# A planned decoder kernel: products of constants in planned TensorE gaps, a shorter chain for the mixing weight, another rule for the order

### Which function is being tuned?

```python
# layer 0, mixing: upper-triangular weight, zero below the diagonal
i, j = jnp.arange(S)[:, None], jnp.arange(S)[None, :]
e  = jnp.where(j >= i, j - i, 0)
Wr = jnp.where(j >= i, weight[0][:, None] * dv0 ** e, 0)
Wc = jnp.where(j >= i, weight[1][None, :] * dv1 ** e, 0)
x  = layernorm(x + (jnp.einsum('bes,st->bet', x, Wr + Wc) + bias))
...
# layer 0, experts: out += where(expert == e, (silu(xs @ gate[e]) * (xs @ up[e])) @ down[e], 0)
...
```

### Which lines change?

The identity and the block of ones get a load group of their own ahead of the loads of the mixing weight, and the loads of the opening change their order and queue. The chain that makes the mixing weight has fewer, wider instructions. Its block below the diagonal, which is zero, is neither made nor multiplied. The planner may pass over the part that could start first for a more urgent one that starts within a `PATIENCE` (0.30 us on TensorE, 0.15 us on the other engines), and starts from urgencies shaken with a seed. The 36 `warm` parts go; in their place, every planned idle place of TensorE of 0.8 us or more behind 9 us gets one with 512-column products of constants, for 70% of the place's length, in a bank that is free by the plan before the place begins.

```diff
-KEEP_WARM = 36
+QUEUED = 3
...
+    PATIENCE = {"PE": 30, "ACT": 15, "DVE": 15, "POOL": 15, "SP": 0}
...
+        shake = np.random.default_rng(seed).normal(0, 0.3, len(self.parts))
+        urgency, best = {k: v[3] + float(d) for (k, v), d in zip(self.parts.items(), shake)}, None
...
+    def keep_warm(self, least, share, start):
...
+        for k in self.order["PE"]:
+            at, idle = self.starts[k], self.starts[k] - busy
+            if idle >= least and busy >= start:
...
+                if free:
+                    _, b, freed = min(free, key=lambda f: f[0])
+                    w = ("warm", 0, sum(o[0] == "warm" for o in order))
+                    self.parts[w] = ("PE", 22 * max(1, int(share * idle / 22)), [], 0, 1, w)
+                    self.banks[w], self.room[w] = [b], [freed]
+                    order.append(w)
+            order.append(k)
+            busy = at + self.parts[k][1]
+        self.order["PE"] = order
...
-                    score = (at, urgency[k])
-                    if found is None or score < found[0]:
-                        found = (score, k, at)
...
+                if some:
+                    last = min(some)[0] + self.PATIENCE.get(e, 0)
+                    at, urgent, k = min((s for s in some if s[0] <= last), key=lambda s: (s[1], s[0]))
...
-    p.settle(8, 60)
+    p.settle(8, 37, 38)
+    p.keep_warm(80, 0.7, 900)
...
+    def ld_id(u, g):
+        for name in k.first:
+            load(kc[name], K[name][0], dma["id"])
+
     def ld_mix(u, g):
-        for name in k.first:
-            load(kc[name], K[name][0], dma["mix"])
...
     def turn(u, n):
         B = lane(u)
         if u < NB and n == 0:
-            pe.wait_ge(dma["mix"], 16 * 7)
+            pe.wait_ge(dma["id"], 16 * 2)
...
-                    for c in range(C):
-                        mm3(o, cut(B.xT, ALL, c, rows), cut(k.w_mix, ALL, c, ALL), c == 0, False)
+                    mm3(o, cut(B.xT, ALL, 0, rows), cut(k.w_mix, ALL, slice(0, S)), True, False)
+                    mm3(o[:, P:S], cut(B.xT, ALL, 1, rows), cut(k.w_mix, ALL, slice(S, S + P)), False, False)
...
     def warm(u, n):
-        pe.wait_ge(dma["const"], 16 * k.n_const)
+        pe.wait_ge(dma["id"], 16 * 2)
         b = bank("warm", 0, n)
-        for m in range(2):
-            last = mm(b[:, 0:D], kc["identity_bf"], kc["causal_rows"], start=True, stop=True)
-        last.then_inc(says("warm"), 1)
+        for m in range(k.plan.parts[("warm", 0, n)][1] // 22):
+            mm(b[:, 0:4 * P].rearrange("p (n q) -> p n q", n=4), kc["all_ones"], kc["all_ones"].unsqueeze(1).broadcast_to([P, 4, P]), start=True, stop=True)
...
     def pm_w(u, g):
         dve.wait_ge(*done("pm_mm", 0))
         b = bank("pm_mm", 0)
...
-        V.tensor_tensor(pre.wcol, pre.wcol, pre.power[0][:, 1, :], ALU.mult)
+        dve.wait_ge(dma["mix"], 16 * 5)
+        V.tensor_tensor(pre.wcol, pre.wcol, pre.power[:, 0, 1, :], ALU.mult)
         dve.step(V.tensor_tensor(pre.wrow, pre.wrow, b[:, S:2 * S], ALU.mult))
-        for c in range(C):
-            last = V.tensor_scalar(pre.pw[1][:, c, :], pre.wrow, pre.power[1][:, 1, c:c + 1], None, ALU.mult)
...
+        blocks = [(slice(0, S), slice(0, S)), (slice(S, S + P), slice(P, S))]
+        for c, (own, cols) in enumerate(blocks):
+            last = V.tensor_scalar(pre.pw[1][:, own], pre.wrow[:, cols], pre.power[:, 1, 1, c:c + 1], None, ALU.mult)
...
```

### Where does the old version spend its time?

One profiled execution on the slowest core, in us unless ns is written; L12 is line 12 of the kernel. 1 busy time (PEld: TensorE's weight loads), 2 busy tenths in 40 slices (PEclk: granted clock), 3 DMA queues, 4 the chain that ended last, 5 costly groups with the idle time before them and its releaser, 6 DMA issues. The chain is left out here.

```text
span 651.9 us, 14593 instructions
## 1 busy us (share of the span) xinstructions
PE 570.5 (88%) x5377; PEld 449.9 (69%) x5377; DVE 478.0 (73%) x1289; ACT 384.9 (59%) x826; POOL 374.7 (57%) x469
## 2 busy tenths in 40 slices
PE   3798989988779798886978999999888989999995
PEld 3576667777667455554446889877767768888885
DVE  2875746868678988775878867678888598676675
ACT  2467666866665555551854655657557455555673
POOL 3356362745756166677998743564567344325796
PEclk9798999999878999998989999999999899999998
DMA  8714220410256344436111000011001100000001
GB/s 227 257 42 122 71 79 17 130 52 17 72 157 178 114 130 120 124 113 195 51 31 33 18 2 2 2 32 35 1 2 34 33 1 2 1 1 3 2 1 65
DMA packets 50418, 41.85 MB, mean 64 GB/s; under 512 B 15514, under 2 KB 48924, under 8 KB 50332
## 3 DMA queue, kind: packets, MB, share of 16 engines
q1 hardware_dynamic: 45580, 34.59, 17.9%
q0 software_dynamic: 1536, 4.20, 2.0%
q10 hardware_dynamic: 3232, 2.13, 1.1%
HBM read 31.59 MB, written 10.35 MB: 64 GB/s over the span
## 5 line engine op out<-in xcount | busy, mean ns | idle before, releaser
L1790 DVE TENSOR_TENSOR first<-bank,first 128x512 f16<-128x512 f32 (+3 forms) x141 | 75.6, 556 | 19.2 <-ACT first L1625 11.6
L1044 PE MATMUL bank<-c_identity,first 128*128 128x128 f32 (+2 forms) x353 | 59.9, 285 | 15.4 <-DMA wide<-in_L_attn_weight 9.3
L2263 POOL TENSOR_TENSOR first<-first 128x512 f16<-128x512 f32 x44 | 50.8, 1158 | 31.6 <-ACT first L1677 29.1
L1037 PE MATMUL bank<-wide,first 128*128 128x256 f16 (+3 forms) x199 | 55.5, 288 | 11.4 <-DVE first L1790 5.8
L1044 PEld LDWEIGHTS bank<-c_identity,first 128*128 128x128 f32 (+2 forms) x353 | 40.5, 142 | 24.9 <-DMA wide<-in_L_attn_weight 9.3
L1038 PE MATMUL bank<-wide,first 128*128 128x256 f16 (+3 forms) x199 | 55.4, 288 | 0.0
L1039 PE MATMUL bank<-wide,first 128*128 128x256 f16 (+3 forms) x199 | 55.3, 288 | 0.0
L2241 POOL TENSOR_TENSOR first<-first,minus_half 128x2 f32<-128x2 f32 x30 | 22.4, 747 | 48.1 <-DVE first L1900 48.1
L1044 PE MATMUL bank<-c_identity,wide 128*128 128x128 f32 (+3 forms) x203 | 34.7, 293 | 6.0 <-ACT wide L1616 1.1
L1669 ACT ACTIVATE first<-bank 128x512 f16<-128x512 f32 x44 | 25.6, 596 | 22.3 <-PE bank L1289 8.5
L1790 DVE TENSOR_TENSOR wide<-bank,wide 128x512 f16<-128x512 f32 (+3 forms) x57 | 35.2, 634 | 3.2 <-ACT wide L1656 2.1
(11 more groups left out here) (471 smaller groups left out, 2098.8 us busy)
## 6 DMA issues: line engine op xcount, KB each, us to landing
first<-sent_rows SPq DMA_DIRECT2D x20, 128.0 KB, 2.0
made_rows<-first SPq DMA_DIRECT2D x20, 128.0 KB, 1.9
wide<-in_L_ffn_gate_w SPq DMA_DIRECT2D x8, 256.0 KB
wide<-in_L_ffn_up_w SPq DMA_DIRECT2D x8, 256.0 KB
wide<-in_L_ffn_down_w SPq DMA_DIRECT2D x8, 256.0 KB
wide<-in_L_xattn_Wq SPq DMA_DIRECT2D x8, 256.0 KB
wide<-in_L_xattn_Wo SPq DMA_DIRECT2D x16, 128.0 KB
wide<-in_L_ffn_w_gate_up SPq DMA_DIRECT2D x8, 256.0 KB
```

What stands on the lines that cost most here:

```text
L1037: mm(o, lhs[0], rhs[0], start=start, stop=False)
L1044: last = nc.tensor.transpose(view[0:m, c0:c0 + n], src, kc["identity" if dt == F32 else "identity_bf"][0:n, 0:n])
L1790: return V.tensor_tensor(lo, whole, hi, ALU.subtract)
L2263: G.tensor_tensor(B.pl[r], B.pf, B.ph[r], ALU.subtract).then_inc(says("ex_l"), 1)
```

### What were the times without the change?

| | us |
|---|---|
| median of 3 runs (653.24 to 659.38) | 653.96 |
| the profiled execution | 653.19 |
| its span | 651.9 |
| TensorE busy (PE) | 570.5, 88% |
| VectorE busy (DVE) | 478.0, 73% |
| ScalarE busy (ACT) | 384.9, 59% |
| GpSimd busy (POOL) | 374.7, 57% |

### What was expected?

The prediction took TensorE to bound the kernel, busy for 570.5 of 651.9 us, but unevenly. Its terms, -4 -2 -6 +3 -5 = -14 us, gave 640 us, with a range of 626 to 655 us.

### Faster or slower?

Change in run time: -2.7%.

The changed kernel takes 638.48 us (median of 6 runs, 637.91 to 640.5) against 655.12 us of the kernel before in the same comparison: a ratio of 0.9727, 95% interval 0.9674 to 0.978. It is faster, by 16.6 us. The profiled execution took 638.61 us; its span is 637.3 us, its mean granted clock 0.979 in place of 0.966.

The account below looks back on a forecast made before the run.

Parts of the forecast that it names:

- the narrower product: Mixing product in each of 8 units: six 256-column products become 128 columns wide; 2.6 us reckoned, 2 us counted as saved.
- The first mixing product about 4 us earlier: Opening: with the identity counted by itself and a shorter chain, the product starting at 20.78 us comes about 4 us earlier.
- The clock, 6 us back: Low-clock stretches after TensorE's waits lose an estimated 11 us; constants multiplied in the waits win 6 us back.
- 3 us of delay by the fillers: New fillers in TensorE's order delay it where the planned idle place is missing on the chip: 3 us lost.
- the 72 old filler products: Old fillers that go away; they filled waits, so nothing was counted for them.
- The new order is worth some 5 us by itself: Gain of some 5 us from the new order alone, called the least certain term.
- The cap named for it: Limit on the new order's gain: the late stage has only about 12 us of idle time to take.
- The way to the other side: Fillers miss real gaps or wait for a PSUM bank, some 12 us on the path, order gains nothing: 660 us.

### Why the total came out right, and its terms did not

The forecast was 640 us; the changed kernel takes 638.5 us against 655.1 us. That the total fits is in large part luck: of the five terms only the narrower product's came out at about its size as far as the runs show it, and the others made up for each other.

**The main cause.** The gain comes from the order on the engines that the planner laid from the new loads and lengths, together with fillers in that order's gaps. With all the new work and the new fillers, but in the old order with the old loads, the kernel took 652.4 us; with the order and the loads laid anew by the old rule it took 639.8 us: 12.6 of the 16.6 us. The two need each other: without any fillers the new order and work took 649.3 us against 655.8 us of the old, 6.5 us less; with the new fillers in both it is 639.8 against 653.5 us, 13.7 us less. What the trace shows of it: the loads of layer 1's Fourier weights are issued from 4.95 us on instead of 14.08 us, and about 6.5 us of TensorE's products with them (1.99 + 0.60 + 1.89 + 1.99) run ahead of the first mixing product, where TensorE had idle time in the old order, and no longer behind 24 us among the units' own work. The tile table that the experts start from then comes at 203.7 us instead of 212.4 us. How the 12.6 us divide into this, the rest of the loads, the new planned lengths and the chance of a newly laid plan was not tried and stays open; some 4.6 us of them lie in layer 1, whose parts the change does not touch.

**"The first mixing product about 4 us earlier".** This step failed: it came 0.59 us earlier, at 20.19 us. The mixing weight was indeed ready 4.8 us sooner, its low part at 15.05 instead of 19.84 us, but the new order had put the Fourier products ahead of the mixing product. With only the work of the opening made new and the old order kept, the kernel gained 1.0 us on the same order with the old work.

**The narrower product, 2 us.** The step held as far as it can be seen: with the empty block made and multiplied again the changed kernel took 640.8 us, 2.4 us more, with intervals that overlap. In the trace the products start 0.11 us apart at 256 columns and 0.055 us apart at 128. The Trainium skill, "TensorE: Matmul & The Clock Gate", section "Back-to-back issue gap", gives a single product's gap at the upper clock as its columns over 2.4 GHz plus 2.5 ns, which is 109 and 56 ns; the trace agrees. For products in a stream, each with its weight load, the same section gives about 81 ns at 128 columns; these products come in such a stream, and the measured 55 ns decides.

**The clock, 6 us back, and 3 us of delay by the fillers.** Only the sum of the two was measured, and its size of 3 us was too small here: without its fillers the changed kernel took 643.4 us, so they are worth 4.9 us, and 9.5 us in the order by the old rule. The mechanism was right in the new orders: the granted clock from 130 to 163 us is 1.00 with the fillers and 0.84 without. The Trainium skill, the same page, section "What's actually happening", says that the throttled clock is the default and activity releases it; these two rows agree. But the term was worked out from low-clock stretches of the old order, and there it failed: the old kernel without any fillers took 655.8 us and with the new ones 653.5 us, both within the interval of no difference, although the mean granted clock of the profiled executions rose from 0.968 to 0.981. That the 72 old filler products filled waits and count for nothing fits, but is not shown by itself: without them the old kernel took 655.8 us, no change that the interval shows, and its order was laid anew as well.

**"The new order is worth some 5 us by itself".** This term was mis-sized. If it means the new rule, patience and shaken urgencies, it is worth 1.3 us beside the fillers (639.8 to 638.5 us; patience without shaking took 638.4 us) and 5.9 us without them (649.3 to 643.4 us). But the order is laid anew by any change of parts or loads, and with the new loads and lengths that was worth 12.6 us. The cap named for it, some 12 us of idle time in the late stage, is not contradicted: from the first gather of the experts' rows on, which ends layer 0, 6.8 us were gained. But 7.8 us were gained ahead of it, which the cap left out.

**The way to the other side,** fillers that miss the real gaps, happened at one place without delaying what stood behind. Of the changed kernel's fillers, 27 stand in the longest place that got any; they ran first, for 5.99 us, then TensorE waited 5.34 us for a load, and the clock of the next 5 us was 0.68. They stood in time that was lost in any case: the kernel before waits for the same load, 5.66 us behind its own fillers.

### What carries over to other kernels?

Where a planner lays the order, every change of a part's length or of a load is also a change of the order; run the new work in the old order before crediting the work, and the new order by the old rule before crediting the rule. Look in the opening for what can run while TensorE idles, and load that first: here an order that moved 6.5 us of products there was worth 12.6 us in all, the less work of the opening 1.0 us; what the move is worth alone was not tried. And try fillers of constants in the order in which they are to stand: here they were worth 9.5 us in one order and nothing clear of the noise in another.

### What was unexpected of the hardware?

The mean granted clock of the profiled executions did not order the kernels: 0.981 with a span of 651.5 us (old order, new fillers), 0.979 with 637.3 us (the changed kernel), 0.965 with 637.2 us (patience without shaking). Among executions of one kernel it does go with the time: in one comparison the kernel before took 650.72 us at 0.972 and 657.91 us at 0.954. So the mean clock compares executions of one order, and not two orders; which stretches ran at the lower clock, and what they held up, is not in it. And fillers laid ahead of a wait do not cover a wait that outlasts them: 9.88 us of them in a place of 17 us left 7.23 us of idleness behind, and the work after it started at 308.74 us, against 307.90 us without any.
